# Moving a weight load, a clear, two preparations and four copies in a one-core graph transformer layer

## The edit

- The query weight is loaded after two pairs of tiles, not three.
- `Cx` is cleared by VectorE (three rows, as before), GpSimd (five, and ahead of two iotas) and ScalarE (two); before, GpSimd cleared seven. ScalarE issues its DMAs for the edges behind its table load.
- VectorE prepares the edges behind the second pair of tiles, with two copies of transposed tiles inside that work; the third to fifth pairs follow.
- The first stage's PSUM ring goes from 6 to 8 banks up to the last transposed tile, and some reads on ScalarE change places.
- GpSimd writes the ones in `V` and scales the router weight; before, VectorE did so.
- In the last stage ScalarE takes the square roots and the normalised rows of the first two tiles before it copies their transposes, and VectorE makes the second tile's scales at once.

```diff
-TURNS = Turns((6, 0, [
+TURNS = Turns((8, 0, [
     ("xnT", ["act", "dve"] * 2), ("mix_q", ["act"] * 2), ("xnT", ["act", "dve"]), ("mix_q", ["act"]),
-    ("xnT", ["act", "dve"]), ("mix_q", ["act"]), ("xnT", ["act", "dve"]), ("mix_q", ["act"] * 8),
+    ("xnT", ["act", "dve"]), ("mix_q", ["act"]), ("xnT", ["act", "dve"]),
+]), (6, 0, [
+    ("mix_q", ["act"] * 8),
...
 # sync
             for i in range(5):
-                if i == 3:
+                if i == 2:
                     sp.dma_start(mW[:, 0], A["mWqT"]...
...
 # gpsimd
+            nc.gpsimd.memset(zero[:, :], 0.0)
...
             gp.drain().then_inc(consts, 1)
+            nc.gpsimd.memset(Cx[:, CX_DVE:NB - CX_ACT, :], 0.0)
             nc.gpsimd.iota(iotaW[:, :], ...
             nc.gpsimd.iota(iotaL[:, :, :], ...
-            nc.gpsimd.memset(Cx[:, CX_DVE:, :], 0.0)
             gp.drain().then_inc(cx_zero, 1)
...
                 nc.gpsimd.tensor_tensor(XR[:, t, :], XR[:, t, :], row("mbo"), ALU.add).then_inc(xr_made, 1)
+
+            nc.gpsimd.memset(V[:, :, :, 1, :], 1.0)
+            gp.drain().then_inc(v_ones, 1)
+            gp.wait_ge(filled, TURNS.filled("rb", 0))
+            for k in range(KD):
+                nc.gpsimd.tensor_scalar(Wr_s[:, k, :], Wr_s[:, k, :], col("g1", k), None, ALU.mult)
+            gp.drain().then_inc(wr_scaled, 1)
...
 # vector
             for i in range(2):
                 x_stats(i)
                 x_scales(i)
-            x_stats(2)
-            xnT_read(1)
-            x_scales(2)
-            xnT_read(3)
-            x_stats(3)
-            x_stats(4)
-            x_scales(3)
-            x_scales(4)
-
             v.wait_ge(edges_in, 16 * 2 * len(PARTS))
...
             v.drain()
+            xnT_read(1)
+            xnT_read(3)
             V_.tensor_copy(e_f[:, 0, :], e_h[:, 0, :])
...
             v.drain().then_inc(ends_local, 1)
+
+            x_stats(2)
+            x_scales(2)
+            x_stats(3)
+            x_stats(4)
+            x_scales(3)
+            x_scales(4)
...
-            v.wait_ge(cx_zero, 1)
+            v.wait_ge(cx_zero, 2)
...
-            for k in range(KD):
-                i = V_.tensor_scalar(Wr_s[:, k, :], Wr_s[:, k, :], col("g1", k), None, ALU.mult)
-            i.then_inc(wr_scaled, 1)
-            V_.memset(V[:, :, :, 1, :], 1.0)
...
                 if g >= 2:
-                    if g != 3:
+                    if g >= 4:
                         scales(g - 1)
...
-                if g == 0:
-                    scales(0)
+                if g < 2:
+                    scales(g)
...
 # scalar (the five DMA issues move from its start)
             S_.activation(spare[:, 0:1], eps[0:1, :], ACT.Sqrt, bias=eps[0:1, :])
+            (the DMA issues)
+            S_.copy(Cx[:, NB - CX_ACT:, :]..., zero[:, :].to_broadcast([128, CX_ACT * (N + W)])).then_inc(cx_zero, 1)
...
             xnT_read(0)
+            xnT_read(2)
             x_std(2)
-            xnT_read(2)
             x_norm(2)
...
             features(1)
+            x_norm(4)
             xnT_read(4)
-            x_norm(4)
             features(2)
             xnT_read(6)
+            features(3)
             xnT_read(8)
-            for i in range(3, 12):
+            for i in range(4, 12):
...
             for g in range(2):
                 stds(g)
                 normed(g)
+            for g in range(2):
                 f_read(g)
...
 # tensor (waits only)
                 for m in range(KD):
+                    if c == 1:
+                        read_by_now("mix_q", (2, 2, 2, 3)[m])
...
-                    if t < 2:
-                        read_by_now("mix_q", 8 + 2 * t + w)
+                    if t == 0:
+                        read_by_now("mix_q", 10 + w)
...
+            pe.wait_ge(v_ones, 1)
```

More of the change, by code:

```diff
@@ L25 @@
 NB = 10
-CX_DVE = 3
+CX_DVE, CX_ACT = 3, 2
 CB = 6
@@ L213, in block_kernel @@
         spare = keep("spare", [1, 12], F32)
+        zero = keep("zero", [128, 1], F32)
         counted = keep("counted", [1, 2], F32)
@@ L394, in block_kernel @@
         head_kept = sem("head_kept")
-        st_used = sem("st_used")
+        st_used, v_ones = sem("st_used"), sem("v_ones")
         wr_scaled, hT_scaled, hT_scaled2 = sem("wr_scaled"), sem("hT_scaled"), sem("hT_scaled2")
@@ L1178, in reads @@
                 a.wait_ge(filled, TURNS.filled(name, i))
[L1180 to L1183, removed]
             def x_std(i):
@@ L1210, in _ @@
             S_.activation(spare[:, 0:1], eps[0:1, :], ACT.Sqrt, bias=eps[0:1, :])
+            for j, w in enumerate(("src", "dst")):
+                for p0, p1 in PARTS:
+                    a.dma_start(e_i[p0:p1, j, :], A[w][p0:p1, :]).then_inc(edges_in, 16)
+            a.dma_start(cols[:, :], A["cols"]).then_inc(cols_in, 16)
+            S_.copy(Cx[:, NB - CX_ACT:, :].rearrange("p q n -> p (q n)"), zero[:, :].to_broadcast([128, CX_ACT * (N + W)])).then_inc(cx_zero, 1)
             for i in range(2):
```

## What the kernel has to compute

```python
edge_index = jnp.stack([src, dst])
xn = _layernorm(x, axis=-1)
x = x + gnn(xn, edge_index, ...) + mix(xn, ...)      # exp(q.k) per edge, summed per receiver; elu+1 linear attention
h = _layernorm(x)
# in the ffn: h2 = ln(h)*g+b; combine = top-2 softmax weights of (h2 @ Wr) @ codebook.T
hmoe = moe + shared                                  # 64 experts, top 2, and a shared one times 0.25
f = _ln(hmoe, ffln_g, ffln_b)
f = _silu(f @ Wf1 + bf1) @ Wf2 + bf2
x = x + h + hmoe + f
```

## The kernel as it stood

| | |
|---|---|
| median of 3 runs | 888.22 us (887.15 to 889.78) |
| profiled execution | 888.11 us, its span 886.1 us |
| TensorE matmul busy | 844.7 us, 95% of the span |
| VectorE busy | 517.3 us, 58% |
| ScalarE busy | 287.5 us, 32% |
| GpSimd busy | 153.1 us, 17% |
| chain of waits that ended last, by engine | PE 69%, DVE 12%, DMA 6%, issue 5% |

### One profiled run, no edit

The page is one execution under the profiler, slowest core; times in us unless marked ns, Lnnn a source line. Parts: engine busy times, 40 slices in busy tenths (PEclk is TensorE's granted clock), DMA queues, the critical chain, the costliest instruction groups (busy, mean ns, idle before and its releaser), DMA issues.

```text
span 886.1 us, 11946 instructions
## 1 busy us (share of the span) xinstructions
PE 844.7 (95%) x3978; PEld 492.3 (56%) x3978; DVE 517.3 (58%) x1317; ACT 287.5 (32%) x560; POOL 153.1 (17%) x168
## 2 busy tenths in 40 slices
PE   3999999999989999999999999999999999999897
PEld 2565556655567444444456587456456545654464
DVE  7787677666776999999855584222223222222472
ACT  4531111200105666666334332223122212222283
POOL 6100002300100000000000211344422222222340
PEclk9999999999999999999999999999999999999999
DMA  9410000000327350510211524898898888895723
GB/s 274 166 49 1 1 1 1 1 0 1 136 96 173 84 117 1 116 49 1 68 62 46 181 106 163 276 314 317 302 320 318 321 315 289 320 317 209 201 54 94
DMA packets 41340, 129.81 MB, mean 146 GB/s; under 512 B 8393, under 2 KB 8835, under 8 KB 40639
## 3 DMA queue, kind: packets, MB, share of 16 engines
q1 hardware_dynamic: 32955, 110.76, 39.0%
q0 software_dynamic: 7872, 17.94, 5.6%
q10 hardware_dynamic: 452, 0.34, 0.2%
HBM read 118.48 MB, written 19.68 MB: 156 GB/s over the span
## 4 chain that ended last, share of the span: by engine, by line
PE 69%; DVE 12%; DMA 6%; issue 5%; DVEq 4%; ACT 2%; SPq 1%; POOL 1%; POOLq 0%; ACTq 0%
PE ps L1480 8%; DVE att L934 7%; PE ps L1739 7%; PE ps L1660 6%; PE ps L1757 6%; PE ps L1646 6%; DMA Zg<-z_d,gat 4%; PE ps L1458 4%; PE ps L1524 4%; PE ps L1611 4%; PE ps L1532 4%; PE ps L1441 3%; PE ps L1602 2%; PE ps L1575 2%; PE ps L1729 2%
## 5 line engine op out<-in xcount | busy, mean ns | idle before, releaser
L1085 DVE TENSOR_SCALAR hgT<-ps,cols 128x128 f32<-128x128 f32 x152 | 51.8, 403 | 152.1 <-PE ps L1729 142.1
L934 DVE TENSOR_TENSOR att<-es,C 125x832 f32<-125x832 f32 (+1 forms) x120 | 116.2, 1010 | 4.7 <-ACT es L1262 4.0
L1262 ACT ACTIVATE es<-ps 125x832 f32<-125x832 f32 (+1 forms) x120 | 95.4, 867 | 54.7 <-PE ps L1564 53.9
L1575 PE MATMUL ps<-att,V 125*64 125x416 f32 (+1 forms) x480 | 96.7, 525 | 5.5 <-DVE att L934 4.5
L1660 PE MATMUL ps<-Ws_s,hsT 128*125 128x512 f32 x160 | 75.0, 607 | 0.0
L1646 PE MATMUL ps<-hT,Ws_s 128*128 128x250 f32 x320 | 72.8, 379 | 0.4 <-issue 0.4
L1480 PE MATMUL ps<-mW,xnT 128*125 128x512 f32 x160 | 72.2, 594 | 0.0
L1739 PE MATMUL ps<-W,hgT 128*64 128x256 f32 x576 | 70.1, 385 | 0.4 <-DVE hgT L1085 0.4
L1646 PEld LDWEIGHTS ps<-hT,Ws_s 128*128 128x128 f32 x320 | 58.9, 189 | 19.4 <-issue 13.2
L1757 PE MATMUL ps<-W,ehT 128*64 128x512 f32 x288 | 68.0, 592 | 0.7 <-ACT ehT L1339 0.7
L608 POOL DMA_INDIRECT y_d<-eo,lst x35 | 35.6, 1018 | 177.2 <-ACT eo L1347 177.2
(11 more groups left out here) (249 smaller groups left out, 1204.1 us busy)
## 6 DMA issues: line engine op xcount, KB each, us to landing
W<-in_W SPq DMA_DIRECT2D x144, 512.0 KB
Kst<-qk_d SPq DMA_DIRECT2D x32, 156.2 KB, 5.6
Qst<-qk_d SPq DMA_DIRECT2D x32, 156.2 KB, 5.8
Yt<-y_d SPq DMA_DIRECT2D x10, 448.0 KB
Ws_s<-in_Ws SPq DMA_DIRECT2D x2, 2048.0 KB, 9.9
qk_d<-qk_hi POOLq DMA_DIRECT2D x4, 625.0 KB, 3.6
qk_d<-qk_lo POOLq DMA_DIRECT2D x4, 625.0 KB, 4.7
z_d<-yz POOLq DMA_DIRECT2D x10, 250.0 KB, 2.7
```

The costliest lines, as they stand in the source:

```text
L934: V_.tensor_tensor(att[:, n % AB, :, 0:w], es[:, n % EB, :, 0:w], C[:, s, o:o + w].unsqueeze(1).to_broadcast([P, 2, w]), ALU.mult).then_in ...
L1085: i = V_.tensor_scalar(hgT[:, u, k, :], bank(u, 128, 128, k * 128), col("g1", k), col("b1ln", k), ALU.mult, ALU.add)
L1262: S_.activation(es[:, n % EB, :, 0:w], scores_of(n, w), ACT.Exp, scale=float(DK) ** -0.5).then_inc(s_exp, 1)
L1575: k = MM(sums_of(i, 64 * j, 64, w), V[:, s, pair, j:j + 2, :], att[:, n % AB, j, 0:w], start=s == 0, stop=s == T - 1, skip_group_check=True)
```

## Expected

TensorE was taken to bound nearly all of the program (95% busy), so only its waits could pay: 1.3 + 2.0 + 0.7 = 4.0 us, from 888.2 to 884.2 us, 8 in 10 between 881.8 and 887.2.

## Measured

Change in run time: -0.46%.

| | before | after |
|---|---|---|
| median | 888.64 us (885.59 to 891.57, 15 runs) | 884.76 us (880.48 to 889.30, 15 runs) |
| profiled execution, its span | 888.11 us, 886.1 us | 881.54 us, 879.5 us |
| TensorE matmul busy | 844.7 us, 95% | 843.0 us, 96% |
| VectorE busy | 517.3 us, 58% | 513.0 us, 58% |

The ratio is 0.9954, with a 95% interval of 0.9939 to 0.9968: 2.8 to 5.4 us faster. The two traces differ by 6.6 us, because the traced run of after is one of the quicker of its kernel; so the traces are read stretch by stretch.

A forecast was written before the change was run, and what follows sets the result against it.

The forecast's parts named there:

- Middle: TensorE's 2.52 us wait while VectorE scales the router weight and fills V with ones; moving both to GpSimd saves 2.0 us.
- Start: First stage: splitting GpSimd's clear of the count matrix frees a held-up VectorE operation; normalisation gains 1 to 2, 1.3 us kept.
- the gain would be partly stalled away: First stage: edge preparation precedes three pairs' statistics, so GpSimd's all-reduce and the one-hots come later; 1.3 us kept.
- End: Last stage: the second tile's square root, unblocked from a ScalarE copy, shortens VectorE's 1.07 us idle time; 0.7 us saved.
- The way to the other side: First stage: late edges delay tile copies and all-reduce, starving TensorE 4 to 5 us; about 889.5 us, slower 0.08.

## Afterwards

### Why the prediction was right, and where it missed

The forecast was 884.2 us, from 4.0 us saved at three places where TensorE waits; the median was 884.76 us, 3.9 us less than before (interval 2.8 to 5.4). There are traces of six kernels: the one before, the whole change, and four with a part of it. The main cause is the middle: 3.1 us, by moving two preparations from VectorE to GpSimd, the largest gain in the traces and the one that is the same in each of them. The step of the forecast that failed is the size of this term.

- **Middle, forecast 2.0 us, measured 3.1: the mis-sized term.** VectorE scaled the router weight and filled `V` with ones while TensorE waited 2.52 us for a count addition. With only these two moved to GpSimd, the stretch from the first key and value matmul to the first transpose of the counts took 207.83 us instead of 210.91; with the whole change it took 207.84, and in three kernels without the move 210.93 to 210.94. The wait itself gave 1.4 us, from 2.52 to 1.10. Transfers alone do not lower it: with the two preparations alone moved, the DMA engines moved 403 GB/s right behind the short wait, as much as the 410 around the end of the long one, and the clock stayed at 1.00. The forecast counted a wait as lost time alone, and not what the engine does slowly after it. The Trainium skill, page "TensorE: Matmul & The Clock Gate", section "What's actually happening", says that throttled is the default state and that activity releases it. These rows agree with that: the clock fell behind the wait, and behind the matmuls that followed it was back at 1.00 from 260 us on.
- **Start, forecast 1.3 us; 1.0, 0.5 and 0.1 us kept in three traces.** Before, GpSimd's clear held a small VectorE operation for 2.98 us, until 11.04 us. With five rows the clear was over at 7.48 us, as forecast, but the operation still took 1.23 us: it ended at 8.95 us, just behind GpSimd's second iota (8.93), in all three kernels with the new first stage, whether it began at 7.72, 8.06 or 8.33 us. The forecast did not count the iotas, which the change put behind the clear. The Trainium skill, page "SBUF — State Buffer", section "Who interferes with whom", says that a VectorE operation in a mode that uses the pair of ports shared with GpSimd is blocked for the whole of a GpSimd instruction that got the pair first. The 2.98 us, beside the 0.16 of the same operation undisturbed, agree. The query matmuls started 2.16 us earlier.

  That ScalarE's clear would push back the first square root by about 1 us was right, at 0.5 to 1.3 us (VectorE waited 0.85, 1.38 and 1.65 us for it in the three kernels, not 0.39), but it cost nothing, as the iota ended later still. That TensorE's wait right before the query matmuls would shrink, because VectorE's copy of the fourth tile now comes ahead of the third pair's scales, was wrong: it was 0.85 us after 0.93. It is the time of this copy (0.68 us), which cannot begin before TensorE has transposed the tile; with the edges prepared behind this copy, so that VectorE sat idle ahead of it, the wait was still 0.82 us. Nor does the moved weight load show: before the change it landed 10.0 us behind its issue at 3.49 us, well ahead of the query matmuls at 17.44.

  That the gain would be partly stalled away was right: 1.16 of the 2.16 us were gone by the first key and value matmul. In the trace of the whole change 0.55 us of this went around TensorE's wait for the counts, because the all-reduce came later; 0.31 at ScalarE's copy of the seventh tile; and 0.28 in the first sixteen query matmuls, which ran slower. With the first stage alone it was 1.25 us at the counts and 0.60 in the sixteen; with the edges prepared late nothing at the counts, but 1.19 at ScalarE's copy and 0.50 in the sixteen. The part in the sixteen is not shown to come from the change: in three kernels with the old first stage they took 8.47, 8.51 and 9.94 us. The first stage alone measured 2.1 us faster, interval 0.5 to 3.6, though its trace, of a run of 888.47 us where the median is 886.67, kept only 0.1 us at that point; how much most runs keep is left open.
- **End, forecast 0.7 us, 0.9 to 1.3 in the traces, but by another step.** VectorE's wait for the second tile's square root went from 1.07 to 0.39 us, as forecast (its own working gave 0.6 us, not 0.7). TensorE did not wait less for that: its waits between the last shared product and the last network's second layer were 2.18, 0.67 and 0.39 us before, 3.24 in sum, and 0.67, 1.37 and 1.56 after, 3.60 in sum. What the forecast left out, and what gave the gain, is again the clock. Behind the wait of 2.18 us it fell to 0.50, and the next sixteen matmuls took 5.2 to 6.6 us in the four profiles with the old order; with the shorter waits of the new order it stayed at 1.00, and they took 3.65 in both profiles. The last 56 to 58 us were 56.94 to 58.18 with the old order, 56.07 and 56.22 with the new. By itself the order showed no difference in the runs (ratio 1.0001, 0.9981 to 1.0021); 1.15 us, what its trace shows, is 0.13%, within that interval.
- **The way to the other side**, edges that land late and starve TensorE of counts for 4 to 5 us, did not come about: VectorE waited 1.03 us for the edges, the all-reduce came 1.65 us later than before, and TensorE waited 0.39 us for the counts.

That the sum came out closer than its terms is in part luck: the middle was 1.1 us too small and the end up to 0.6, the start about 0.3 too large. The three gains in the traces add up to 5.4 us, the upper end of the interval around the measured 3.9. By the ratios the start and the middle alone gave 2.1 us each (intervals 0.5 to 3.6 and 0.3 to 3.9) and the end nothing that can be measured. The traces of before and after differ by 1.2 us more in a stretch that the change does not touch, and where the five profiles other than that of after scatter by 0.85; no part of the change was shown to cause that.

### What to carry to other kernels

Price a wait of TensorE with what follows it: look at the granted clock and at the length of the same matmul before and behind the wait, and add the slow stretch to the saving. Where short operations of one engine sit right before the one that TensorE needs, as here at 252 us, moving them to an idle engine that reached that place long ago is worth more than its row shows. When a change shortens a wait of another engine, look whether TensorE's own waits shrink: at the end VectorE waited 0.68 us less and TensorE 0.36 us more. A lead gained at the start is kept only if every later producer moves with it; here at most 1.0 of 2.16 us was kept, and the later counts, ScalarE's copy and slower first matmuls took the rest.

### What the runs showed of the hardware

- Waits of TensorE of 2.52 us in the middle and 2.18 us in the last stage were followed by a granted clock near half in four of four profiles each; 1.10 us at the first of these places was not, in two of two. In the last stage with the new order, neither were waits of 1.15 to 1.56 us, in two of two.
- A VectorE operation on 125x2 elements, 0.16 us by itself, lasted until GpSimd's instruction beside it ended: a clear (2.98 us) and, in three profiles, an iota (1.23, 0.89 and 0.62 us).
- At the start the first query matmuls run at nearly half speed although the granted clock of the stretch reads 1.00, and for how long differs between runs of the same code. With the last stage's order alone, and with the GpSimd preparations alone (their first stages are the same), the matmuls of 21 to 23 us were (nanoseconds, minimum, median and maximum):

```profile
L1459 PE MATMUL ps<-xnT,mW x6: 580/582/583, 20.8 to 22.9; 128*128 128x500 f32 x6
```

```profile
L1461 PE MATMUL ps<-xnT,mW x4: 1041/1041/1041, 20.1 to 22.6; 128*128 128x500 f32 x4
```

- The scatter of the runs goes in part with the clock: over the 98 runs of all kernels, with each kernel's mean taken off, 0.001 less mean granted clock went with 0.64 us more time (least squares, correlation -0.72).
- GpSimd's all-reduce of 0.81 us stands behind 5.5 to 6.3 us of idle time with no row of its own, in all six profiles. With the whole change its input was ready at 17.1 us, but GpSimd's additions ended at 27.34, and 5.54 us of idle time still followed them.
